# A fused transformer kernel on eight cores: the order of VectorE's, ScalarE's and TensorE's steps in the first two turns of a layer is changed

## The chip, the cores and the metric

The kernel runs on all 8 cores of one Trainium2 chip. The metric is the device time of the slowest core in microseconds. Each core computes the whole of the first three layers and its own part of what follows; the cores don't talk to each other.

## The reference, cut to what matters

Four layers of a linear attention with a feed-forward part, on 4096 tokens of 256 features (the attention sums run over all tokens), then a mixture of experts and a second block. The change lies in the four layers:

```python
for i in range(4):
    residual = x
    q, k, v = x @ Wq[i] + bq[i], x @ Wk[i] + bk[i], x @ Wv[i] + bv[i]
    Q, K = elu(q) + 1.0, elu(k) + 1.0
    KV, Ksum = sum_over_tokens(K * v), sum_over_tokens(K)
    V = Q * KV * (1.0 / (Q * Ksum + 1e-06))
    a = gelu(gelu(V @ Wo[i] + bo[i]))
    x = layer_norm(a + residual)
    residual = x
    h = gelu(x @ W1[i] + b1[i])            # 256 -> 1024
    x = layer_norm(gelu(h @ W2[i] + b2[i]) + residual)
```

## The kernel before

Data lie with features on the partitions (two chunks of 128) and tokens in the free dimension. Layers 0 to 2 cut the 4096 tokens into 9 tiles: tile 0 and tile 8 of 256 tokens, the others of 512. Layer 3 has 2 tiles, of 320 and 512 tokens. Full precision is had by splitting each operand into a high and a low part: a product of one 128-row output takes six matmuls (`products`, lines 121, 122 and 126), the last two of which read the low part of the moving operand.

A layer has three stages. In `project` all keys, values and queries are made and summed up into `tot`. Then comes a `prologue`, which brings tile 0 through attention, and then one `turn` per tile. Turn j makes the feed-forward of tile j and, beside it, the attention of tile j + 1 (`attn`), the values `V` of tile j + 2 (`v`) and the last norm of tile j - 1 (`norm`).

Every engine has its own hand-written order, and semaphores tie them together. In a turn:

- VectorE makes `V` in two halves. `denominator` is one instruction (line 1011), `quotient` a reciprocal and a multiply (lines 1017, 1019). `sum_a` adds the residual into `ga` (line 1028), `measure_a` takes statistics (lines 211 to 218), `norm_a` normalises (line 223), `rest_a` makes the low part `x_l` of the attention's result (line 1043). The same with `_b` is the last norm. `V` of tile 1 lies in the second half of `x1`, which the profile calls `x`.
- ScalarE copies `V` to its high part `v_h` (`v_high`, line 693), applies the two GELUs behind the attention product (`gelus_a`, lines 701 and 703), evacuates the norm into `x_h` and `x1` (`evac_norm_a`, lines 709 and 712), and makes two GELUs per hidden product, `hf` and `h_h` (`hidden`, lines 747 and 750).
- GpSimd makes the low parts `v_l` (line 573) and `h_l` (line 595) and the root of the norms (line 230).
- TensorE runs through steps n = 0 to 10 of a turn: hidden product n (`first_product`), from step 3 on output product n - 3 (`second_product`, lines 887 to 891), and at given steps the attention product (`product_a`), the transposes of `ga` to tokens (`tokens_a`, line 135) and back to channels (`channels_a`, line 142). `attention_steps(j)` gives those three steps.

Hidden products use two PSUM banks in turn, so product n waits for the GELUs of product n - 2:

```python
if ffn > 0 or n >= R_BANK:
    pe.wait_ge(s["h_s"], q + 1 - R_BANK)
```

In the prologue of ScalarE both copies of tile 1's `V` stand last, just ahead of turn 0 and its first `hidden`. TensorE's matmuls on the identity (line 149) fill waits in the prologue and compute nothing that is used.

Of the kernel before, what the change touches and what calls it, by code (L numbers as in the profile page):

```python
# [105 lines left out]
def wait(eng, sem, count):  # L106

    if count > 0:
        eng.wait_ge(sem, count)
# [265 lines left out]
def layers(nc, m, io):  # L375

    ctx = ExitStack()
    with ctx:
# [35 lines left out]
        def tiles(L):  # L414

            return TILES if L < LAYERS - 1 else WINDOW_TILES
# [12 lines left out]
        def g_of(L, t):  # L429
            return NL * L + t  # L430
# [60 lines left out]
        def vec(L, name, c, table=None):  # L491
            a = L * LCOLS + LAYER_COLS[name] + c
            return (m.prm if table is None else table)[:, a:a + 1]
# [4 lines left out]
        def parts(L, j):  # L498

            n = len(tiles(L))  # L500
            return [t if 0 <= t < n else None for t in (j + 2, j + 1, j, j - 1)]

        def attention_steps(j):

            return {0: (1, 3, 7), 1: (2, 5, 7)}.get(j, (0, 4, 6))

        def last_norm_steps(j):

# [2 lines left out]
        def values_in(L, j):  # L511

            n = len(tiles(L))
            steps = {0: [(2, 0, 3)], 1: [(2, 1, 1), (3, 0, 5), (3, 1, 7)]}.get(j, [(j + 2, 0, 3), (j + 2, 1, 7)])
            return [x for x in steps if x[0] < n]

        def query_in(L, j):
# [94 lines left out]
        def _(act):  # L612
# [3 lines left out]
            def gelu_f2(L, t):  # L616
                a, w = tiles(L)[t]
                g = g_of(L, t)
                act.wait_ge(s["w2_mm"], FC * (g + 1))

                wait(act, s["back_b"], g)
                for c in range(KC):
                    e = act.activation(f2[:, c, 0:w], ps[:, 2 + c, 0:w], ACT.Gelu_apprx_tanh, bias=vec(L, "b2", c))
                e.then_inc(s["f2_s"], 1)

            def evac_norm_b(L, t):
                a, w = tiles(L)[t]
                act.wait_ge(s["back_b"], g_of(L, t) + 1)
                for c in range(KC):
                    e = act.activation(xcur[:, c, a:a + w], ps[:, 6 + c, 0:w], ACT.Identity, bias=vec(L, "ln2_b", c), scale=vec(L, "ln2_s", c))  # L630
                e.then_inc(s["evac_b"], 1)
# [63 lines left out]
            def gelus_a(L, t):  # L695
                w, g = tiles(L)[t][1], g_of(L, t)

                wait(act, s["back_a"], g)
                for c in range(KC):
                    act.wait_ge(s["wo_mm"], KC * g + c + 1)  # L700
                    act.activation(ga[:, c, 0:w], ps[:, 4 + c, 0:w], ACT.Gelu_apprx_tanh, bias=vec(L, "bo", c)).then_inc(s["g1_s"], 1)
                act.wait_ge(s["g1_s"], KC * (g + 1))
                act.activation(ga[:, :, 0:w], ga[:, :, 0:w], ACT.Gelu_apprx_tanh).then_inc(s["g2_s"], 1)
# [34 lines left out]
            def turn(L, j):  # L738
                v, attn, ffn, norm = parts(L, j)
                g = g_of(L, j)  # L740

                def hidden(n):
                    w, q = tiles(L)[ffn][1], g * FC + n
                    act.wait_ge(s["w1_mm"], q + 1)

                    wait(act, s["h_l_s"], q + 1 - R_HF)
                    act.activation(hf[:, n % R_HF, 0:w], ps[:, n % R_BANK, 0:w], ACT.Gelu_apprx_tanh, bias=vec(L, "b1", n))  # L747

                    wait(act, s["w2_mm"], q + 1 - R_HH)
                    act.activation(h_h[:, n % R_HH, 0:w], ps[:, n % R_BANK, 0:w], ACT.Gelu_apprx_tanh, bias=vec(L, "b1", n)).then_inc(s["h_s"], 1)  # L750

                if norm is not None:
                    gelu_f2(L, norm)
                for n in range(FC):
                    hidden(n)
                    if n == {0: 1, 1: 3}.get(j, 1) and attn is not None:
                        gelus_a(L, attn)
                    if n == 7 and attn is not None:
                        evac_norm_a(L, attn)
                    if n == 7 and norm is not None:  # L760
                        evac_norm_b(L, norm)
                    for t, c, after in values_in(L, j):
                        if n == after:
                            v_high(L, t, c)
                if j == NL - 2 and L < LAYERS - 1:

                    act.wait_ge(s["q_mm"], KC * NL * (L + 1))
                    act.wait_ge(m.stage_a_in, 16 * (L + 2))
                    act.activation(whi[:, 0:W_O], stage_a[:], ACT.Identity).then_inc(s["next_hi"], 1)
# [150 lines left out]
        def _(dve):  # L920
# [81 lines left out]
            def denominator(L, v, c):  # L1002
                a, w = tiles(L)[v]
                h, out = KC * g_of(L, v), room_of_v(v)[:, c, 0:w]
                if c == 0:
                    dve.wait_ge(s["tot_s"], L + 1)
                    dve.wait_ge(s["q_done"], g_of(L, v) + 1)
                if v != 1:

                    wait(dve, s["v_l_s"], KC * value_before(L, v) + (c + 1 if v else 0))  # L1010
                dve.tensor_scalar(out, Q[:, c, a:a + w], tot[:, c:c + 1], 1e-6, ALU.mult, ALU.add).then_inc(s["den_s"], 1)

            def quotient(L, v, c):
                a, w = tiles(L)[v]
                h, out = KC * g_of(L, v), room_of_v(v)[:, c, 0:w]
                dve.wait_ge(s["den_s"], h + c + 1)
                dve.reciprocal(out, out).then_inc(s["rec_s"], 1)  # L1017
                dve.wait_ge(s["rec_s"], h + c + 1)
                dve.scalar_tensor_tensor(out=out, in0=Q[:, c, a:a + w], scalar=tot[:, KC + c:KC + c + 1], in1=out, op0=ALU.mult, op1=ALU.mult).then_inc(s["v_s"], 1)

            def value(L, v, c):
                denominator(L, v, c)
                quotient(L, v, c)
# [6 lines left out]
            def measure_a(L, t):  # L1030
                g, w = g_of(L, t), tiles(L)[t][1]
                dve.wait_ge(s["tr_a"], g + 1)
                statistics(dve, ps, 4, w, s["st_a"], s["ag_a"], s["var_a"], g + 1, m.stats_a, m.mv_a, m.veps_a, 1e-6)

            def norm_a(L, t):
                dve.wait_ge(s["rs_a"], g_of(L, t) + 1)
                normalise(dve, ps, 4, tiles(L)[t][1], yn_a, m.mv_a, m.rstd_a).then_inc(s["nm_a"], 1)

            def rest_a(L, t):
                w, r = tiles(L)[t][1], t % 2  # L1040
                for c in range(KC):
                    dve.wait_ge(s["evac_a"], KC * g_of(L, t) + c + 1)
                    dve.tensor_tensor(x_l[:, r, c, 0:w], x1[:, r, c, 0:w], x_h[:, r, c, 0:w].bitcast(F32), ALU.subtract).then_inc(s["x_l_s"], 1)  # L1043

            def prologue(L):
                value(L, 0, 0)
                value(L, 0, 1)
                value(L, 1, 0)
                sum_a(L, 0)
                measure_a(L, 0)  # L1050
                denominator(L, 1, 1)
                norm_a(L, 0)
                quotient(L, 1, 1)
                rest_a(L, 0)

            def turn(L, j):
                v, attn, ffn, norm = parts(L, j)
                if j == 0:
                    if v is not None:
                        value(L, v, 0)  # L1060
                    sum_a(L, attn)
                    measure_a(L, attn)
                    norm_a(L, attn)
                    rest_a(L, attn)
                    return
                sum_b(L, norm)
                if j == 1 and attn is not None:
                    value(L, attn, 1)
                if v is not None and j > 1:
                    value(L, v, 0)  # L1070
                measure_b(L, norm)
                if j == 1:
                    norm_b(L, norm)
                    if v is not None:
                        value(L, v, 0)
                if attn is not None:
                    sum_a(L, attn)
                if j > 1:
                    norm_b(L, norm)
                if attn is not None:  # L1080
                    measure_a(L, attn)
                    norm_a(L, attn)
                if v is not None:
                    value(L, v, 1)
                if attn is not None:
                    rest_a(L, attn)
                if query_in(L, j) is not None:
                    query(L, query_in(L, j))
# [1143 lines left out]
```

## Time and profile before

| | us |
|---|---|
| median of the 3 runs shown | 1657.82 |
| lowest and highest of them | 1555.47, 1661.45 |
| the profiled execution | 1546.84 |
| its span, slowest core (core 1) | 1545.2 |
| span of the fastest core | 1540.5 |
| TensorE busy | 1394.6 (90%) |
| VectorE busy | 946.7 (61%) |
| ScalarE busy | 909.9 (59%) |
| GpSimd busy | 702.5 (45%) |

The trace is of one execution. Its times count from the first instruction of core 1. A span is from the first instruction to the last, and 1.6 us of the execution lie around it. The profiled execution lies 9 us below the lowest of the runs and 111 us below their median.

### The profile page before, as it was taken

How to read it: one execution, taken by the hardware profiler on the slowest of the kernel's cores; microseconds unless marked ns; L12 is line 12 of the kernel's file. 1: busy time of each engine (PE TensorE's matmuls, PEld its weight loads, DVE VectorE, ACT ScalarE, POOL GpSimd, SP SyncE). 2: the span in 40 equal slices, each digit the busy share in tenths (PEclk: the TensorE clock that was granted, in tenths of full speed). 3: DMA queues.
4: the chain of work that ended last, by engine and by line, in shares of the span. 5: the costliest groups of instructions: out<-in, count | busy, mean ns of one | idle time of the engine just before them, and what ended most of it. 6: DMA issues, size and time to landing. Idle time of an engine off the chain costs nothing. (4 is left out here: it accounts for less than half of the span.)

```text
span 1545.2 us, 23323 instructions; the slowest of 8 cores (1540.5 to 1545.2 us)
## 1 busy us (share of the span) xinstructions
PE 1394.6 (90%) x7165; PEld 1166.9 (76%) x7165; DVE 946.7 (61%) x1760; ACT 909.9 (59%) x1486; POOL 702.5 (45%) x527
## 2 busy tenths in 40 slices
PE   6897999999987999998978999999788899986697
PEld 6776788888776888887767878887676887775575
DVE  6467688754667788645675887536743674845401
ACT  2785566665885656657865666657455676534111
POOL 2442456546424555545424556455343664305111
PEclk9998999999998999999999999999998999998799
DMA  7110000000110000000100000001401424040000
GB/s 213 55 62 1 1 1 1 1 1 1 50 34 1 1 1 1 1 1 15 52 18 1 1 1 1 1 1 28 130 6 42 130 91 109 20 140 1 1 1 14
DMA packets 15808, 47.56 MB, mean 31 GB/s; under 512 B 1204, under 2 KB 6716, under 8 KB 12872
## 3 DMA queue, kind: packets, MB, share of 16 engines
q1 hardware_dynamic: 15688, 46.07, 10.1%
q8 instruction: 62, 1.02, 0.3%
q14 instruction: 58, 0.48, 0.1%
HBM read 45.52 MB, written 0.55 MB: 30 GB/s over the span
## 5 line engine op out<-in xcount | busy, mean ns | idle before, releaser
L595 POOL TENSOR_TENSOR h_l<-hf,h_h 128x512 fp32r<-128x512 f32 (+2 forms) x232 | 280.8, 1219 | 218.9 <-ACT h_h L750 218.4
L121 PE MATMUL ps<-x_h,whi 128*128 128x512 f32 (+2 forms) x824 | 309.7, 381 | 13.4 <-ACT h_h L750 4.5
L747 ACT ACTIVATE hf<-ps,prm 128x512 f32<-128x512 f32 (+2 forms) x232 | 148.1, 639 | 279.1 <-PE ps L126 199.7
L122 PE MATMUL ps<-x_h,wlo 128*128 128x512 f32 (+2 forms) x824 | 300.4, 369 | 0.0
L126 PE MATMUL ps<-x_l,whi 128*128 128x512 f32 (+2 forms) x824 | 240.4, 373 | 25.4 <-DVE x_l L1043 19.4
L126 PEld LDWEIGHTS ps<-x_l,whi 128*128 128x128 f32 x824 | 149.4, 191 | 58.2 <-issue 32.0
L121 PEld LDWEIGHTS ps<-x_h,whi 128*128 128x128 f32 x824 | 157.1, 191 | 47.7 <-issue 22.9
L122 PEld LDWEIGHTS ps<-x_h,wlo 128*128 128x128 f32 x824 | 157.3, 191 | 23.4
L887 PE MATMUL ps<-h_h,whi 128*128 128x512 f32 (+2 forms) x464 | 170.1, 371 | 0.0
L888 PE MATMUL ps<-h_h,wlo 128*128 128x512 f32 (+2 forms) x464 | 168.5, 368 | 0.0
L1017 DVE RECIPROCAL V<-V 128x512 f32<-128x512 f32 (+2 forms) x50 | 146.0, 2921 | 5.2
L750 ACT ACTIVATE h_h<-ps,prm 128x512 fp32r<-128x512 f32 (+2 forms) x232 | 147.4, 635 | 0.0
L891 PE MATMUL ps<-h_l,whi 128*128 128x512 f32 (+2 forms) x464 | 133.6, 369 | 3.7 <-POOL h_l L595 3.7
L563 POOL TENSOR_TENSOR x_l<-xcur,x_h 128x1024 fp32r<-128x1024 f32 (+3 forms) x32 | 68.8, 2153 | 83.9 <-DVE x_h L934 83.9
L641 ACT ACTIVATE neg<-ps,nprm 128x512 f32<-128x512 f32 (+3 forms) x130 | 80.5, 642 | 43.3 <-PE ps L126 42.2
L573 POOL TENSOR_TENSOR v_l<-V,v_h 128x512 fp32r<-128x512 f32 (+2 forms) x50 | 61.2, 1227 | 96.5 <-ACT v_h L693 96.5
L887 PEld LDWEIGHTS ps<-h_h,whi 128*128 128x128 f32 x464 | 87.3, 188 | 15.9
L888 PEld LDWEIGHTS ps<-h_h,wlo 128*128 128x128 f32 x464 | 87.5, 189 | 15.1
L891 PEld LDWEIGHTS ps<-h_l,whi 128*128 128x128 f32 x464 | 83.6, 188 | 20.0 <-issue 4.3
L1043 DVE TENSOR_TENSOR x_l<-x,x_h 128x512 fp32r<-128x512 f32 (+2 forms) x58 | 44.0, 775 | 67.4 <-ACT x L712 67.3
L956 DVE SCALAR_TENSOR_TENSOR neg<-ps,neg 128x512 f32<-128x512 f32 (+3 forms) x72 | 42.6, 629 | 61.0 <-ACT neg L647 61.0
L230 POOL TENSOR_TENSOR rstd_a<-veps_a,minus_half 128x4 f32<-128x4 f32 (+2 forms) x37 | 36.0, 972 | 93.7 <-DVE veps_a L218 77.4
(330 smaller groups left out, 2972.8 us busy)
## 6 DMA issues: line engine op xcount, KB each, us to landing
xcur<-in_wmoe SPq DMA_DIRECT2D x9, 1024.0 KB, 6.3
stage_b<-in_wl SPq DMA_DIRECT2D x16, 320.0 KB, 3.1
wide<-in_wmoe SPq DMA_DIRECT2D x5, 1024.0 KB, 6.1
xt<-in_x SPq DMA_DIRECT2D x8, 512.0 KB, 7.5
stage_b<-in_wl SPq DMA_DIRECT2D x16, 256.0 KB, 2.8
xcur<-in_wf SPq DMA_DIRECT2D x4, 1024.0 KB, 11.4
wide<-in_wmod SPq DMA_DIRECT2D x2, 1536.0 KB, 13.7
stage_a<-in_wl SPq DMA_DIRECT2D x4, 768.0 KB, 5.4
```

Source lines behind the costliest of these rows:

```text
L121: pe.matmul(out, wh, mh, start=start and i == 0, stop=False)
L122: pe.matmul(out, wl, mh, start=False, stop=False)
L126: mm = pe.matmul(out, wh, ml, start=False, stop=stop and i == k - 1)
L563: pool.tensor_tensor(lo[:, :, 0:w], xcur[:, :, a:a + w], hi[:, :, 0:w].bitcast(F32), ALU.subtract).then_inc(s["xa_l_s"], 1)
L595: pool.tensor_tensor(h_l[:, n % R_HH, 0:w], hf[:, n % R_HF, 0:w], h_h[:, n % R_HH, 0:w].bitcast(F32), ALU.subtract).then_inc(s["h_l_s"], 1)
L641: act.activation(out[:, c, 0:w], ps[:, bank + c, 0:w], ACT.Relu, bias=vec(L, bias, c, nprm), scale=-1.0).then_inc(done, 1)
L747: act.activation(hf[:, n % R_HF, 0:w], ps[:, n % R_BANK, 0:w], ACT.Gelu_apprx_tanh, bias=vec(L, "b1", n))
L750: act.activation(h_h[:, n % R_HH, 0:w], ps[:, n % R_BANK, 0:w], ACT.Gelu_apprx_tanh, bias=vec(L, "b1", n)).then_inc(s["h_s"], 1)
L887: pe.matmul(ps[:, 2 + c, 0:w], wh, h_h[:, n % R_HH, 0:w], start=n == 0, stop=False)
L888: pe.matmul(ps[:, 2 + c, 0:w], wl, h_h[:, n % R_HH, 0:w], start=False, stop=False)
L891: mm = pe.matmul(ps[:, 2 + c, 0:w], weight(whi, W_2, n, D, c), h_l[:, n % R_HH, 0:w], start=False, stop=n == FC - 1)
L1017: dve.reciprocal(out, out).then_inc(s["rec_s"], 1)
```

## The change

Four orders are changed. In the prologue VectorE makes the rest of tile 0 ahead of the last quotient of tile 1. In turn 0 it makes the denominator of the second half of tile 2's `V` between statistics and norm of tile 1, and the quotient between norm and rest; before, all of it was in turn 1. ScalarE's and GpSimd's copies of that half move from step 1 of turn 1 to step 7 of turn 0. TensorE's attention steps go from (1, 3, 7) to (2, 4, 8) in turn 0 and from (2, 5, 7) to (0, 4, 7) in turn 1, and ScalarE's GELUs behind the attention product from step 1 to 2 and from 3 to 1.

```diff
         def attention_steps(j):
 
-            return {0: (1, 3, 7), 1: (2, 5, 7)}.get(j, (0, 4, 6))
+            return {0: (2, 4, 8), 1: (0, 4, 7)}.get(j, (0, 4, 6))
...
         def values_in(L, j):
 
             n = len(tiles(L))
-            steps = {0: [(2, 0, 3)], 1: [(2, 1, 1), (3, 0, 5), (3, 1, 7)]}.get(j, [(j + 2, 0, 3), (j + 2, 1, 7)])
+            steps = {0: [(2, 0, 3), (2, 1, 7)], 1: [(3, 0, 5), (3, 1, 7)]}.get(j, [(j + 2, 0, 3), (j + 2, 1, 7)])
             return [x for x in steps if x[0] < n]
...
                     hidden(n)
-                    if n == {0: 1, 1: 3}.get(j, 1) and attn is not None:
+                    if n == {0: 2}.get(j, 1) and attn is not None:
                         gelus_a(L, attn)
...
                 norm_a(L, 0)
+                rest_a(L, 0)
                 quotient(L, 1, 1)
-                rest_a(L, 0)
...
                     measure_a(L, attn)
+                    if v is not None:
+                        denominator(L, v, 1)
                     norm_a(L, attn)
+                    if v is not None:
+                        quotient(L, v, 1)
                     rest_a(L, attn)
                     return
                 sum_b(L, norm)
-                if j == 1 and attn is not None:
-                    value(L, attn, 1)
```

VectorE, the end of the prologue of layer 0 (`x_l` is the rest of tile 0, `x` is `V` of tile 1):

```order
 L1011 TENSOR_SCALAR x<-wide,tot 128x512
 L223 TENSOR_SCALAR ga<-ps,mv_a,rstd_a 128x256 x2
+L1043 TENSOR_TENSOR x_l<-x,x_h 128x256 x2
 L1017 RECIPROCAL x<-x 128x512
 L1019 SCALAR_TENSOR_TENSOR x<-wide,tot,x 128x512
-L1043 TENSOR_TENSOR x_l<-x,x_h 128x256 x2
```

The rest has moved ahead of the reciprocal and the multiply.

VectorE, turn 0 of layer 0 from the statistics of tile 1 on, before:

```order
L218 TENSOR_SCALAR veps_a<-mv_a 128x4
L223 TENSOR_SCALAR ga<-ps,mv_a,rstd_a 128x256 x4
L1043 TENSOR_TENSOR x_l<-x,x_h 128x512 x2
L939 TENSOR_TENSOR f<-f,x 128x2x256
L1011 TENSOR_SCALAR V<-wide,tot 128x512
L1017 RECIPROCAL V<-V 128x512
L1019 SCALAR_TENSOR_TENSOR V<-wide,tot,V 128x512
```

and in the changed kernel:

```order
L218 TENSOR_SCALAR veps_a<-mv_a 128x4
L1011 TENSOR_SCALAR V<-wide,tot 128x512
L223 TENSOR_SCALAR ga<-ps,mv_a,rstd_a 128x256 x4
L1017 RECIPROCAL V<-V 128x512
L1019 SCALAR_TENSOR_TENSOR V<-wide,tot,V 128x512
L1043 TENSOR_TENSOR x_l<-x,x_h 128x512 x2
L939 TENSOR_TENSOR f<-f,x 128x2x256
```

The second half of tile 2's `V` now stands around the norm of tile 1 and ahead of its rest.

TensorE, turn 1 of layer 0 from the end of its first hidden product on, with the semaphores waited for, before:

```order
L126 MATMUL ps<-x_l,whi 128x512 [waits x_l_s]
L126 MATMUL ps<-x_l,whi 128x512
L121 MATMUL ps<-x_h,whi 128x512 [waits h_s]
L122 MATMUL ps<-x_h,wlo 128x512
L121 MATMUL ps<-x_h,whi 128x512
L122 MATMUL ps<-x_h,wlo 128x512
L126 MATMUL ps<-x_l,whi 128x512 x2
L135 MATMUL ps<-ident,f 128x128 [waits y2_s,su_nm]
```

and in the changed kernel:

```order
L126 MATMUL ps<-x_l,whi 128x512 [waits x_l_s]
L126 MATMUL ps<-x_l,whi 128x512
L121 MATMUL ps<-v_h,whi 128x512 [waits v_h_s,evac_a]
L122 MATMUL ps<-v_h,wlo 128x512
L121 MATMUL ps<-v_h,whi 128x512
L122 MATMUL ps<-v_h,wlo 128x512
L126 MATMUL ps<-v_l,whi 128x512 [waits v_l_s]
```

The attention product of tile 2 has moved ahead of hidden products 1 and 2 and of the transposes of tile 0.

## Rows read from the trace of the kernel before

**Rows 1.** The page, part 1: busy us (share of the span) xinstructions of each engine.

```profile
PE 1394.6 (90%) x7165; PEld 1166.9 (76%) x7165; DVE 946.7 (61%) x1760; ACT 909.9 (59%) x1486; POOL 702.5 (45%) x527
```

**Rows 2.** Spans of the cores, with the mean granted clock: the slowest.

```profile
core 1: 1545.2 us, clock 0.967
```

**Rows 3.** TensorE's waits, 112 to 1200 us: us in total, times, longest.

```profile
PE ps L126 <- DVE x_l L1043: 19.4, 8, 4.2
PE ps L121 <- ACT v_h L693: 15.2, 7, 2.7
PE ps L135 <- DVE ga L1028: 8.8, 8, 1.5
```

**Rows 4.** TensorE in order of time, layer 0: start, us, instruction [idle before <-releaser].

```profile
140.67 0.77 PE L126 MATMUL ps<-x_l,whi 128*128 128x256 f32 x2 [4.21 <-DVE x_l L1043]
...
150.61 1.06 PE L135 MATMUL ps<-ident,ga 128*128 128x128 f32 x8 [1.28 <-DVE ga L1028]
...
157.59 1.06 PE L142 MATMUL ps<-ident,ga 128*128 128x128 f32 x8 [0.22 <-DVE ga L223]
...
162.48 0.69 PE L126 MATMUL ps<-x_l,whi 128*128 128x512 f32 x2 [0.75 <-DVE x_l L1043]
...
168.98 0.47 PE L121 MATMUL ps<-v_h,whi 128*128 128x512 f32 x1 [2.57 <-ACT v_h L693]
...
176.53 0.40 PE L121 MATMUL ps<-x_h,whi 128*128 128x512 f32 x1
...
177.92 0.39 PE L887 MATMUL ps<-h_h,whi 128*128 128x512 f32 x1
...
182.11 1.04 PE L135 MATMUL ps<-ident,ga 128*128 128x128 f32 x8
```

**Rows 5.** VectorE in order of time, layer 0.

```profile
133.51 3.34 DVE L1017 RECIPROCAL x<-x 128x512 f32<-128x512 f32 x1
136.96 0.75 DVE L1019 SCALAR_TENSOR_TENSOR x<-wide,tot,x 128x512 f32<-128x512 f32 x1
137.63 2.89 DVE L1043 TENSOR_TENSOR x_l<-x,x_h 128x256 fp32r<-128x256 f32 x2
...
155.54 1.90 DVE L223 TENSOR_SCALAR ga<-ps,mv_a,rstd_a 128x256 f32<-128x256 f32 x4 [1.26 <-POOL rstd_a L230]
160.97 1.36 DVE L1043 TENSOR_TENSOR x_l<-x,x_h 128x512 fp32r<-128x512 f32 x2 [3.53 <-ACT x L712]
...
167.87 0.75 DVE L211 BATCH_NORM_STATS2 stats_b<-ps 128x6 f32<-128x256 f32 x2
...
176.12 0.75 DVE L1019 SCALAR_TENSOR_TENSOR V<-wide,tot,V 128x512 f32<-128x512 f32 x1
...
179.13 1.23 DVE L1028 TENSOR_TENSOR ga<-ga,xcur 128x1024 f32<-128x1024 f32 x1 [2.25 <-ACT ga L703]
```

**Rows 6.** ScalarE in order of time, end of the prologue and first GELU of layer 0.

```profile
135.39 1.02 ACT L712 ACTIVATE x<-ps,prm 128x256 f32<-128x256 f32 x2
...
137.86 0.63 ACT L693 ACTIVATE v_h<-x 128x512 fp32r<-128x512 f32 x1 [0.94 <-DVE x L1019]
141.53 0.48 ACT L747 ACTIVATE hf<-ps,prm 128x256 f32<-128x256 f32 x1 [3.04 <-PE ps L126]
```

**Rows 7.** GpSimd in order of time, layer 0.

```profile
137.06 3.18 POOL L573 TENSOR_TENSOR v_l<-x,v_h 128x512 fp32r<-128x512 f32 x2 [4.57 <-ACT v_h L693]
...
151.70 1.28 POOL L573 TENSOR_TENSOR v_l<-V,v_h 128x512 fp32r<-128x512 f32 x1
```

**Rows 8.** Busy time by stretch; the fraction behind POOL's entry is the granted clock.

```profile
141.00:146.00 5.00, 5.00 (x17) 4.23 (x17) 4.11 (x2) 2.31 (x5) 1.46 (x2) 0.50 0.02 3
146.00:148.00 2.00, 2.00 (x14) 1.78 (x13) 0.00 (x0) 0.76 (x2) 0.00 (x0) 0.93 0.00 0
170.00:174.00 4.00, 3.84 (x11) 2.96 (x11) 2.95 (x5) 0.00 (x0) 2.11 (x3) 0.57 0.01 4
```

**Rows 9.** TensorE in order of time, layer 3, turn 0.

```profile
1127.08 0.87 PE L126 MATMUL ps<-x_l,whi 128*128 128x320 f32 x2 [3.97 <-DVE x_l L1043]
```

## The prediction

> **What bounds the kernel now.** I read the busy shares first: TensorE is busy for 90% of the span and no other engine for more than 61% [rows 1], so time can only come from the gaps of TensorE. The waits of TensorE over the four layers come next [rows 3]: the longest are for `x_l` from VectorE (19.4 us, 8 times), for `v_h` from ScalarE (15.2 us, 7 times), and for `ga` from `sum_a` (8.8 us, 8 times). The rows of layer 0 in order of time put them in one place, the prologue and the first two turns [rows 4]. In turn 0 TensorE stands 4.21 us for the first tile's `x_l`, then 1.28 us for `ga` and 0.22 us for the norm. In turn 1 it stands 0.75 us for `x_l` and 2.57 us for `v_h` of tile 2. That is 9.0 us. The eight waits for `x_l` are two in each of the four layers; in layer 3, which has two tiles, the first is 3.97 us [rows 9].
>
> Waiting also costs speed. After the 4.21 us the granted clock is 0.50 from 141 to 146 us and 0.93 for the next two, so TensorE is at its 1.2 GHz level; after the 2.57 us it is 0.57 from 170 to 174 us [rows 8]. At half clock half of the time is lost: 2.5 us for the first stretch and some 1.5 us for the second. Layer 0 so loses 9.0 + 4.0 = 13.0 us here, and the four layers at most 52 us.
>
> **Step 1, the rest moved up (prologue).** Today the first tile's `x_l` stands behind a reciprocal of 3.34 us and a multiply of 0.75 us, and then takes 2.89 us for two pieces [rows 5]. Its input is ready when ScalarE's copies end at 136.4 [rows 6]. Moved up, it starts there. A piece of 512 columns takes 0.68 us where nothing is in its way (1.36 for two at 160.97) [rows 5], so two of 256 end near 137.0, and TensorE goes on at 137.15 and not at 140.67: **3.5 us off this wait**.
>
> What is late next: the quotient starts 3.5 us later and `V` of tile 1 is complete at 137.0 + 3.34 + 0.75 + gaps = 141.2, not at 137.7. ScalarE's two copies into `v_h` stand ahead of the first `hidden` in its order. Before, the second started at 137.86 and the first GELU found its product at 141.53 [rows 6]; now the copy runs from 141.3 to 142.0, and a pair of GELUs of some 0.85 us ends at 142.8. TensorE has two PSUM banks for hidden products, so it does products 0 and 1 by 138.2 and then needs that GELU for product 2, which the change has put ahead of the attention product. It stands from 138.2 to 142.9: **4.7 us added**. Two waits of 0.7 and 4.7 us replace one of 4.2.
>
> Such a gap lowered the clock before, so I take the same 2.5 us again. At best, if only some 1.5 us are lost (the second stretch's price), product 2 and the attention product of tile 1 end at 147.4, at worst at 148.8. Before, the same work would have ended near 147.7. This step gives between -0.3 and +1.1 us.
>
> **Step 2, attention a step later in turn 0.** The tokens of tile 1 wait for the GELUs and the sum behind the attention product. A block of six matmuls takes 1.40 us at 512 columns (176.53 to 177.92) [rows 4] and so 0.70 us at tile 0's 256. Three blocks and the wait of 1.28 lay behind the product, 3.4 us; now four blocks lie there, 2.8 us. It leaves 0.6 us: **0.7 us gained**. The channels come at the earliest 6.98 us after the tokens started (150.61 to 157.59) [rows 4]. Between them now lie the transposes (0.8 us) and seven blocks, 5.7 us, where eight blocks left 0.2: **1.0 us added**. The denominator of tile 2 runs on VectorE beside GpSimd's root, so it costs nothing; its cover is the norm's wait of 1.26 us for that root [rows 5], and without it 0.5 us would be added. Turn 0 then ends between 0.4 us earlier and 0.9 us later than today's 160.6 (four matmuls and the wait of 0.75 stand between that and 162.48 [rows 4]).
>
> **Step 3, the second value of tile 2 between norm and rest.** VectorE's norm ends near 157.8 to 159.0 and the quotient takes 4.2 us, to 162.0 to 163.3. Only then comes the rest of tile 1, 1.36 us for its two pieces, so `x_l` is complete at 163.4 to 164.7 where it was at 162.3. ScalarE's `v_h` copy also stands ahead of `gelu_f2` of tile 0, without harm: its sum is needed one product later. TensorE's first product of turn 1 waits about 0.5 us for `x_h` and 1.9 us for `x_l`, against 0.75: **1.6 us added**. The attention product of tile 2 now comes right behind it. `v_h` is there at 162.8 to 164.1 and `v_l` 1.28 us of GpSimd later [rows 7], at most 165.5, just as four of its matmuls are done: **2.6 us gained**, and the half-clock stretch of 1.5 us perhaps with it. The product ends at 167.1 to 169.5; today, less the two hidden products and four transposes that stood ahead of it, that is 170.3. Here the change is ahead by 0.8 to 3.2 us.
>
> **Step 4, the tokens of tile 2 at step 4, not 5.** VectorE's order in turn 1 is sum, statistics and norm of tile 0, first value of tile 3, then `sum_a`. The statistics need the transposes of tile 0, which now follow the attention product and hidden product 1. From statistics to the end of that value VectorE took 9.0 us (167.87 to 176.87), 8.1 without a held instruction of 1.1, and `sum_a` takes 1.23 [rows 5]. So the tokens can start 1.4 (hidden product 1) + 0.4 (four transposes) + 8.1 + 1.2 + 0.3 (hand-overs) = 11.4 us after the attention product. TensorE has six blocks of 1.40 us and the four transposes to do, 8.8 us. It stands **2.6 us** (0.5 of it for a GELU at block 4) where today it stands for none. The tokens end at 179.3 to 181.7. Today they start at 182.11 with two more blocks done [rows 4], which makes 180.1 for the end. Against today layer 0 is between -0.8 and +1.6 us; a half-clock stretch behind this wait would add 1.4, so the ends are -0.8 and +3.0. I take **+0.8 us**, nearer the lower end, as the +1.6 has a slow stretch of turn 1 in it already. Behind it channels and the turns after find the order of today.
>
> **The sum.** Three layers at +0.8 us are +2.4 us. Layer 3 has steps 1 and 2 only: 2.8 us come off its 3.97, about 0.4 come off the tokens, and the new waits are near 3 and 1 us, so I take +0.6 us with bounds of -1 and +2. Together **+3.0 us**, between 3 x -0.8 - 1 = -3.4 and 3 x 3.0 + 2 = +11. On the profiled execution (1546.84 us, span 1545.2 [rows 2]) that gives 1549.8. The runs shown for the kernel before are 1555.47, 1657.82 and 1661.45: the same program scatters by 106 us. I state the time against their median, 1657.82 + 3 = 1660.8, and the range has to reach down to where the profiled execution stands.
>
> **A rule weighed.** In the prologue the rest takes 2.89 us for 2 x 256 columns while GpSimd makes `v_l` from 137.06 to 140.24 [rows 5, 7], and 1.36 us for 2 x 512 with GpSimd idle. The Trainium skill, page SBUF — State Buffer, section Who interferes with whom, says that a VectorE instruction with two SBUF inputs and a GpSimd instruction that reads SBUF exclude each other, and the one that issues second waits for the whole of the first; these rows agree. By it the moved rest, which starts before GpSimd's first `v_l` of 137.06, keeps the short price that I use; at the row's own 2.89 us it and the quotient behind it would end 2.2 us later, and four layers would make +9 us and not +3.
>
> **Rivals.**
> (a) The rest of tile 1 is caught by `v_l`. It speaks against the change in turn 0: the quotient of tile 2 now directly releases `v_h` and so `v_l`, which can start before the rest's second piece. Then `x_l` is complete 1.28 us of `v_l` later [rows 7], 1.5 us with the gap, in three layers: +4.5, in all +7.5 us, 1665.3. Against it: `v_h` needs 0.65 us first, about as long as the first piece.
> By the Trainium skill's rule (SBUF — State Buffer, Who interferes with whom) this one happens whenever GpSimd issues first.
> (b) The waits shrink without the clock falling. The 4.7 us gap is split by 0.35 us of work and the gap of 2.6 us is gone, so both half-clock stretches could go, 4.0 us a layer less the 1.5 already credited: -2.5 x 4 = -10, in all -7 us, 1650.8. Against it: the new gaps are as long as the old ones.
> (c) Slower by over 2%. Turn 1 leaves VectorE and GpSimd behind, and the lag does not close: each later turn again stands for `sum_a` as in step 4. It decides if the 2.6 us wait recurs in the other turns, 7 a layer in 3 layers: 21 x (2.6 + 1.4) = +84 us at most, and half of them make +42, 1700. Against it: in turns 2 to 8 neither order changes and VectorE is busy for 61% of the span.
> (d) Faster by over 2%. It would need over 33 of the 52 us; that is, `V` of tile 1 arriving without holding ScalarE. The order of ScalarE forbids it. 1620.
> (e) The change moves waits and no time: each wait that goes comes back in full at the next semaphore, 1657.8. The exchange of step 1 speaks for it, the unequal terms of steps 3 and 4 against.
>
> **Chances.** My case 0.50, (a) 0.15, (b) 0.20, (e) 0.08, (c) 0.04, (d) 0.03. A measurement of this kernel can tell some 2% from no change. My case, (a), (b) and (e) all lie within 2%: 0.93; faster 0.03, slower 0.04. My case's own range is 1654 to 1669. The range on record runs from 1540 (the profiled execution less the 7 us of rival (b)) to 1672 (the highest run shown plus the upper bound of 11).
>
> **What would show it.** In layer 0 of the changed kernel: the wait for `x_l` after 136.2 below 1 us; a new wait of 4 to 5 us for `h_h` before product 2, with a clock of 0.5 behind it; a wait near 1 us for the norm of tile 1; 1.5 to 2.5 us for `x_l` at the start of turn 1; none or little for `v_h` of tile 2; and 2 to 3 us for `ga` in turn 1. I am wrong if the new wait for `h_h` is missing, if the turns after turn 1 show gaps, or if the half-clock stretches are gone.

## The result and the profile after

| | us |
|---|---|
| changed kernel, median of 22 runs | 1561.07 (1557.84 to 1674.99) |
| kernel before, median of 22 runs | 1547.49 (1544.5 to 1663.83) |
| changed against before | 1.0086, 95% interval 1.0071 to 1.0102 |
| predicted change | +3.0 us, bounds -3.4 and +11 |
| measured change (0.0086 x 1547.49) | +13.3 us |

The change makes the kernel 0.86% slower. Times above 1590 us, the 1657.82 that the prediction was stated against among them, are of slow executions (in those with a record of each core, four cores ran at a lower clock), and the comparisons leave them out.

The profiled execution of the changed kernel took 1573.08 us, and its cores spread from 1551.3 to 1571.5 us. The rows below are of cores 4 to 7 of it (median 1555.2 us, against 1559.8 for cores 0 to 3). Two rows of the spans:

```profile
core 1: 1571.5 us, clock 0.939
core 4: 1551.3 us, clock 0.963
```

The waits of TensorE in the prologue's end and the first two turns of layer 0, on core 4, come first (us in total, times, longest). The window is the same stretch of the program as in [rows 4].

```profile
PE ps L121 <- ACT h_h L750: 4.8, 2, 4.4
PE ps L135 <- DVE ga L1028: 3.8, 2, 3.3
PE ps L126 <- DVE x_l L1043: 1.9, 2, 1.3
PE ps L121 <- ACT x_h L709: 0.8, 2, 0.4
PE ps L142 <- DVE ga L223: 0.8, 1, 0.8
```

The same view of the kernel before, same core:

```profile
PE ps L126 <- DVE x_l L1043: 5.0, 2, 4.2
PE ps L121 <- ACT v_h L693: 2.6, 1, 2.6
PE ps L135 <- DVE ga L1028: 1.2, 1, 1.2
PE ps L121 <- ACT x_h L709: 0.4, 1, 0.4
PE ps L142 <- DVE ga L223: 0.2, 1, 0.2
```

The waits for `x_l` and `v_h` fell from 7.6 to 1.9 us, as meant. The first one for `h_h` and the one for `ga` took their place, and the sum went from 9.4 to 12.1 us: +2.7 us a layer. In order of time, TensorE on core 4 (start, us, instruction [idle before <-releaser]; compare [rows 4]):

```profile
138.69 0.47 PE L126 MATMUL ps<-x_l,whi 128*128 128x256 f32 x2 [0.62 <-DVE x_l L1043]
...
144.32 0.55 PE L121 MATMUL ps<-x_h,whi 128*128 128x256 f32 x1 [4.44 <-ACT h_h L750]
...
153.84 1.06 PE L135 MATMUL ps<-ident,ga 128*128 128x128 f32 x8 [0.57 <-DVE ga L1028]
...
160.64 1.07 PE L142 MATMUL ps<-ident,ga 128*128 128x128 f32 x8 [0.75 <-DVE ga L223]
...
165.96 0.69 PE L126 MATMUL ps<-x_l,whi 128*128 128x512 f32 x2 [1.30 <-DVE x_l L1043]
...
182.18 1.07 PE L135 MATMUL ps<-ident,ga 128*128 128x128 f32 x8 [3.26 <-DVE ga L1028]
```

Why the `h_h` wait is there stands in ScalarE's rows, same core. The second copy of tile 1's `V` waits 4.28 us for the quotient (`x L1019`) and the first GELU stands behind it, though its product was complete near 139.2. The second copy starts 4.9 us behind the first; in the kernel before it was 1.6 us (136.29 and the 137.86 of [rows 6]).

```profile
137.90 0.64 ACT L693 ACTIVATE v_h<-x 128x512 fp32r<-128x512 f32 x1
142.81 0.63 ACT L693 ACTIVATE v_h<-x 128x512 fp32r<-128x512 f32 x1 [4.28 <-DVE x L1019]
143.35 0.46 ACT L747 ACTIVATE hf<-ps,prm 128x256 f32<-128x256 f32 x1
```

VectorE's rows ahead of the 3.26 us wait, same core, answer to the last three of [rows 5]:

```profile
171.40 0.76 DVE L211 BATCH_NORM_STATS2 stats_b<-ps 128x6 f32<-128x256 f32 x2 [3.90 <-PE ps L135]
172.27 0.25 DVE L215 BATCH_NORM_AGGREGATE mv_b<-stats_b 128x2 f32<-128x6 f32 x2
172.62 1.11 DVE L218 TENSOR_SCALAR veps_b<-mv_b 128x2 f32<-128x2 f32 x1
...
179.63 1.26 DVE L1019 SCALAR_TENSOR_TENSOR V<-wide,tot,V 128x512 f32<-128x512 f32 x1
180.82 1.21 DVE L1028 TENSOR_TENSOR ga<-ga,xcur 128x1024 f32<-128x1024 f32 x1
```

`ga` itself was ready at 174.6 (ScalarE's last GELU over it, 173.53 and 1.06 us), but `sum_a` stood behind the value of tile 3 until 180.8.

**The clock.** TensorE's granted clock over the whole stretch from 137 to 192 us of layer 0, in the changed kernel on core 7 (the fraction behind POOL's entry):

```profile
137.00:192.00 55.00, 42.90 (x236) 36.02 (x237) 35.95 (x53) 27.86 (x51) 24.19 (x23) 0.94 0.00 1
```

The same view of the changed kernel on core 6, the whole stretch and two pieces of it:

```profile
137.00:192.00 55.00, 43.30 (x222) 36.23 (x221) 36.36 (x53) 26.01 (x48) 24.48 (x23) 0.88 0.00 1
162.00:170.00 8.00, 6.48 (x20) 4.92 (x21) 3.71 (x5) 3.94 (x7) 2.69 (x2) 0.79 0.00 1
181.00:187.00 6.00, 4.56 (x18) 4.06 (x19) 3.27 (x11) 0.56 (x1) 0.18 (x1) 0.72 0.00 0
```

The whole stretch in the kernel before, core 7:

```profile
137.00:192.00 55.00, 45.99 (x248) 39.12 (x248) 37.38 (x53) 30.06 (x53) 26.27 (x24) 0.94 0.00 1
```

A mean of 0.94 over 55 us is 6.6 us at the lower of the two levels (1.2 and 2.4 GHz); unrounded it is 6.8 us. Core 7 has the same in both kernels. Core 6 of the changed kernel has 0.88 and so 13.2 us (0.94 before), with two stretches more, one behind the waits of 0.4 and 1.3 us (0.79 from 162 to 170) and one behind the 3.3 us (0.72 from 181 to 187); core 4 has none in these. Which waits are followed by half clock differs from core to core and layer to layer.

The time from the prologue's channels of one layer to those of the next puts both together. It is read off the rows of line 142 that wait for `ga L223` in each prologue, cores 4 to 7, lowest and highest:

| kernel | layer 0 | layer 1 | layer 2 |
|---|---|---|---|
| before | 330.8 to 331.5 | 330.8 to 331.3 | 322.1 to 322.3 |
| changed | 333.6 to 336.1 | 334.0 to 335.9 | 325.6 to 328.0 |

The means differ by 3.2, 3.7 and 4.5 us, 11.4 us together; the change costs most of its time in these three layers. Of the 11.4, three times 2.7 us (8.1) are waits, 0.3 is a longer `x_l` wait in layer 2, and 3.0 are left for half clock. The granted clock bears this out: over the three layers a core has 29.1 us at the lower level before and 37.5 in the changed kernel, means of cores 4 to 7. Layer 3 and all behind it add 0.9 to 1.3 us on these cores. Another 0.5 us lies ahead of layer 0's channels. That makes 13.0 us, and the spans of these cores differ by as much (1554.8 against 1541.7 us in the mean).

### The profile page after: what moved, and what is told of

The parts are those of the page before. It is cut to its first block and busy times, and to the rows that moved or that the text cites. A ratio compares the mean times of both kernels' runs of the same rounds, so it can differ in the third digit from the quotient of the medians.

```text
span 1571.5 us, 23323 instructions; the slowest of 8 cores (1551.3 to 1571.5 us)
## 1 busy us (share of the span) xinstructions
PE 1413.9 (90%) x7165; PEld 1187.0 (76%) x7165; DVE 941.5 (60%) x1760; ACT 909.1 (58%) x1486; POOL 698.9 (44%) x527
## 5 line engine op out<-in xcount | busy, mean ns | idle before, releaser
L121 PE MATMUL ps<-x_h,whi 128*128 128x512 f32 (+2 forms) x824 | 317.8, 390 | 32.2 <-ACT h_h L750 22.8
L122 PE MATMUL ps<-x_h,wlo 128*128 128x512 f32 (+2 forms) x824 | 307.1, 377 | 0.0
L126 PE MATMUL ps<-x_l,whi 128*128 128x512 f32 (+2 forms) x824 | 244.7, 379 | 11.5 <-DVE x_l L1043 6.5
L121 PEld LDWEIGHTS ps<-x_h,whi 128*128 128x128 f32 x824 | 162.7, 197 | 67.9 <-issue 43.3
L126 PEld LDWEIGHTS ps<-x_l,whi 128*128 128x128 f32 x824 | 153.8, 197 | 43.8 <-issue 17.2
L122 PEld LDWEIGHTS ps<-x_h,wlo 128*128 128x128 f32 x824 | 163.1, 198 | 23.6
L1043 DVE TENSOR_TENSOR x_l<-x,x_h 128x512 fp32r<-128x512 f32 (+2 forms) x58 | 35.8, 630 | 74.3 <-ACT x L712 74.1
## 6 DMA issues: line engine op xcount, KB each, us to landing
wide<-in_wmod SPq DMA_DIRECT2D x2, 1536.0 KB, 15.3
```

The source lines that it names most:

```text
L121: pe.matmul(out, wh, mh, start=start and i == 0, stop=False)
L122: pe.matmul(out, wl, mh, start=False, stop=False)
L126: mm = pe.matmul(out, wh, ml, start=False, stop=stop and i == k - 1)
```

## The experiments

Each kernel's ratio is of its runs to those of the kernel before on the same chip. The kernel before had a median near 1555 us beside e1 to e7 and near 1547 us beside e8, e9 and the changed kernel, but a lowest run of 1544.5 to 1545.2 us each time. So ratios from different chips are hard to set against each other, and lowest runs or medians are given where it matters. "Layers" are the times defined above, on cores 4 to 7 if nothing else is said.

**One half of the change alone.** The kernel before, with the prologue's edit:

```diff
                 norm_a(L, 0)
+                rest_a(L, 0)
                 quotient(L, 1, 1)
-                rest_a(L, 0)
```

> The kernel before with one edit: the rest of tile 0 ahead of the last quotient of tile 1. Theory (each wait is exchanged, the cost of the change lies in turns 0 and 1): the wait for x_l of 4.21 us falls to about 0.6, and TensorE then waits 4 to 5 us for v_h and v_l of tile 1 ahead of the attention product, so the time stays within 0.2% of before. Rival (the prologue's edit costs the time, since it holds ScalarE and with it the first GELUs): 3 us a layer slower, ratio 1.006 or more.

Ratio 1.0001 (0.9955 to 1.0047). TensorE in layer 0, core 3:

```profile
139.50 0.48 PE L126 MATMUL ps<-x_l,whi 128*128 128x256 f32 x2 [0.62 <-DVE x_l L1043]
...
144.50 0.77 PE L121 MATMUL ps<-v_h,whi 128*128 128x512 f32 x1 [3.81 <-ACT v_h L693]
```

4.21 us became 0.62 + 3.81 = 4.43: `V` of tile 1 is late by what the rest took ahead of it. Layers 0 and 1 take 331.0 to 332.3 and 331.0 to 331.4 us, in the mean 0.3 and 0.1 us more than before. So the wait is exchanged, as the theory had it, but not without side effects. On core 5 turn 1 of layer 0 begins 27.2 us behind the prologue's channels and not 25.9, and this is won back as the clock no longer falls behind the 2.7 us wait for `v_h` in turn 1. Layer 2 takes 324.5 to 324.6 us on three of the four cores (322.4 on the fourth) where it took 322.2. Those three have one more stretch at the lower level, in a late turn whose orders the edit does not touch. Core 5, this kernel and then the kernel before, granted clock 0.66 and 1.00:

```profile
1036.00:1041.00 5.00, 5.00 (x32) 5.00 (x31) 1.56 (x6) 1.45 (x5) 1.66 (x3) 0.66 0.00 0
```

```profile
1036.00:1041.00 5.00, 5.00 (x45) 5.00 (x44) 1.98 (x9) 2.43 (x7) 2.23 (x4) 1.00 0.00 0
```

The interval of the ratio, 7 us to either side, can't tell these 2 us from none.

The other half, the changed kernel with the rest behind the quotient again:

```diff
                 norm_a(L, 0)
-                rest_a(L, 0)
                 quotient(L, 1, 1)
+                rest_a(L, 0)
```

> The changed kernel with the prologue's edit taken back: the rest of tile 0 behind the quotient again. Theory: x_l waits 4.2 us again, the 4.44 us for h_h go, the other waits of the changed kernel stay (0.6, 0.75, 0.4, 1.3, 0.4 and 3.3 us), which is 10.9 against 9.0 us before: 2 us a layer and a part of the half-clock time, ratio 1.005 to 1.009. Rival (the prologue costs the time): ratio within 0.2% of 1.

Ratio 1.0059 (1.0029 to 1.0090), inside the expected 1.005 to 1.009. Layers take 333.0 to 333.5, 333.8 to 335.7 and 324.4 to 326.6 us. TensorE's waits in the stretch, core 5, the two longest groups:

```profile
PE ps L126 <- DVE x_l L1043: 5.5, 2, 4.2
PE ps L135 <- DVE ga L1028: 3.8, 2, 3.3
```

Turns 0 and 1 carry most of the loss: with the prologue as before, the 3.3 us for `ga` are still there, and the three layers together take 9.1 us more than in the kernel before (11.4 in the changed kernel).

**The wait for `ga` taken away.** The changed kernel, VectorE's order in turn 1:

```diff
                 if j == 1:
                     norm_b(L, norm)
-                    if v is not None:
-                        value(L, v, 0)
                 if attn is not None:
                     sum_a(L, attn)
+                if j == 1 and v is not None:
+                    value(L, v, 0)
```

> The changed kernel with sum_a of tile 2 ahead of the first value of tile 3 in turn 1. If the order of VectorE makes the 3.27 us wait for the tokens of tile 2, it goes: 3.3 us and the half clock behind it in three layers, 10 to 15 us, ratio 0.999 to 1.002. Rival (the wait is passed on): v_h of tile 3 comes 1.2 us later and the statistics of tile 2 wait for the value, so that the channels or the hidden products of turn 1 stand instead and the ratio stays above 1.006.

Ratio 0.9997 (0.9971 to 1.0023). The expected 10 to 15 us came. The tokens of tile 2 in layer 0, core 3, wait for nothing:

```profile
179.19 1.03 PE L135 MATMUL ps<-ident,ga 128*128 128x128 f32 x8
```

The `h_h` wait of 4.4 us stays (4.8 us in two in the stretch, as in the changed kernel). Layer 0 takes 330.0 to 330.3 us. Layer 2 takes 322.2 to 324.6 us, up to 2.4 more than in the kernel before, which evens out what layers 0 and 1 gain. So undoing one order of VectorE in turn 1 takes the loss away: an order which the change made matter and did not touch.

**Half clock by itself.** The changed kernel with matmuls on the identity in its two long waits; their result is not used:

```diff
+                    if j == 0 and n == R_BANK:
+                        keep_busy(pe, ps, 6, ident, 34)
                     if n < FC:
                         first_product(n)
...
                         if n == at_tokens:
+                            if j == 1:
+                                pe.wait_ge(s["g1_s"], KC * (g_of(L, attn) + 1))
+                                pe.wait_ge(s["g2_s"], g_of(L, attn) + 1)
+                                keep_busy(pe, ps, 4, ident, 25)
                             tokens_a(L, attn)
```

> The changed kernel with matmuls on the identity, whose result nothing uses, in its two long waits: 34 ahead of hidden product 2 of turn 0 and 25 ahead of the tokens in turn 1. The waits stay as long as they are, but TensorE is busy in them. If half-clock time is part of the loss: the clock stays at 1.0 in turns 0 and 1, 6.8 to 13.6 us of half clock a layer go, 3.4 to 6.8 us of time, in four layers 14 to 25 us: ratio 0.993 to 1.000. Rival (only the waits count): ratio stays at 1.0086.

Ratio 1.0021 (0.9988 to 1.0055), a little above the expected upper end of 1.000. Its twin is the kernel before with the same filling:

```diff
+                    def rest():
+                        if j == 0:
+                            keep_busy(pe, ps, 6, ident, 32)
+                        pe.wait_ge(s["x_l_s"], KC * (g + 1))
...
                         if n == at_product:
+                            if j == 1:
+                                pe.wait_ge(s["evac_a"], KC * g_of(L, attn))
+                                keep_busy(pe, ps, 4, ident, 19)
                             product_a(L, attn)
```

> The kernel before with matmuls on the identity in its two long waits (32 inside hidden product 0 of turn 0, ahead of its x_l part, 19 ahead of the attention product of turn 1). It is the twin of e3_fill: neither has half-clock time in turns 0 and 1, so only the waits differ, 9.0 us a layer here and 11.7 there. Theory: half clock costs the kernel before 3.4 us a layer, which go (ratio 0.991 to 0.994), and e3_fill stands 2.7 us a layer, 8 to 11 us in all, above this kernel. Rival (the added waits are free and the change loses by the clock alone): this kernel and e3_fill lie within 3 us.

Ratio 0.9918 (0.9882 to 0.9954), median 1540.89 us. The stretch in e3_fill and in its twin, core 7 each:

```profile
137.00:192.00 55.00, 49.33 (x311) 42.55 (x310) 39.22 (x53) 29.12 (x53) 25.17 (x24) 1.00 0.01 1
```

```profile
137.00:192.00 55.00, 50.84 (x314) 44.01 (x315) 40.42 (x53) 31.71 (x57) 26.12 (x24) 1.00 0.00 1
```

Both run at full clock, and on this core layer 0 takes 331.0 and 328.15 us: 2.85 us apart. Before filling it was 330.8 for the kernel before, so its 6.8 us at half clock cost 2.65 us here; in the mean of cores 4 to 7 (layer 0 without core 5, whose row is missing) the filling took 2.6, 1.9 and 2.6 us off the three layers, as half clock came back in later turns of some of them. With both at full clock the waits alone remain: in layers where the clock is 1.0 throughout, 330.9 to 331.1 against 328.2 us. The 2.7 us of waits counted in the rows are the 2.8 us of time, and the rival (the clock alone, the two kernels within 3 us) falls. The expected distance of 8 to 11 us was missed by the ratios, which lie 1.03% or 16 us apart; the lowest runs, 1546.04 and 1536.22 us, lie 9.8 us apart. In layer 2 the distance is 2.8 us where both have the same half-clock time (322.4 on core 4 against 319.6) and 4.3 to 5.4 us on the other cores, where e3_fill has twice as much of it, in turns that were not filled.

**The wait for `h_h` taken away.** From e4_sum_first: the second copy of tile 1's `V` goes from the prologue's end behind GELU pair 2 of turn 0, on ScalarE and GpSimd, and attention follows:

```diff
-            return {0: (2, 4, 8), 1: (0, 4, 7)}.get(j, (0, 4, 6))
+            return {0: (4, 6, 9), 1: (0, 4, 7)}.get(j, (0, 4, 6))
...
-            steps = {0: [(2, 0, 3), (2, 1, 7)], 1:
+            steps = {0: [(1, 1, 2), (2, 0, 5), (2, 1, 7)], 1:
...
                 v_low(L, 1, 0)
-                v_low(L, 1, 1)
...
-                    if n == {0: 5, 1: 5}.get(j, 4) and attn is not None:
+                    if n == {0: 7, 1: 5}.get(j, 4) and attn is not None:
...
                 v_high(L, 1, 0)
-                v_high(L, 1, 1)
...
-                    if n == {0: 2}.get(j, 1) and attn is not None:
+                    if n == {0: 4}.get(j, 1) and attn is not None:
```

> e4_sum_first, and ScalarE's and GpSimd's copies of tile 1's second half moved from the end of the prologue to behind step 2 of turn 0, the attention product of turn 0 to step 4, tokens and channels to 6 and 9 (with the copies of tile 2, the GELUs and GpSimd's root moved to fit: steps 5, 4 and 7). If the order of ScalarE makes the 4.44 us for h_h, they go and about 3 us for the norm of tile 1 come: 3 us a layer below e4_sum_first, ratio 0.992 to 0.996. Rival (the chain of VectorE, quotient to rest of tile 1, sets the end of turn 0 whatever ScalarE does): ratio that of e4_sum_first, 0.999 to 1.001.

Ratio 0.9905 (0.9869 to 0.9942), median 1539.58 us. TensorE in layer 0, core 5:

```profile
138.42 0.47 PE L126 MATMUL ps<-x_l,whi 128*128 128x256 f32 x2 [0.62 <-DVE x_l L1041]
...
139.98 0.36 PE L121 MATMUL ps<-x_h,whi 128*128 128x256 f32 x1 [0.37 <-ACT h_h L748]
...
157.07 1.06 PE L142 MATMUL ps<-ident,ga 128*128 128x128 f32 x8 [2.88 <-DVE ga L223]
```

The 4.44 us are 0.37, and 2.88 us for the norm came, as expected. The channels start 20.0 us after TensorE's first hidden product of turn 0 (137.09), in the changed kernel 23.3 (160.64 - 137.36). Layers 0 and 1 take 327.3 to 329.8 and 327.1 to 328.8 us.

The same without the edit of e4_sum_first, `sum_a` again behind the value of tile 3:

```diff
                 if j == 1:
                     norm_b(L, norm)
+                    if v is not None:
+                        value(L, v, 0)
                 if attn is not None:
                     sum_a(L, attn)
-                if j == 1 and v is not None:
-                    value(L, v, 0)
```

> The changed kernel with the copies of tile 1's second half behind step 2 of turn 0 and the attention steps of turn 0 at 4, 6 and 9 as in e6_defer, but sum_a of tile 2 behind the first value of tile 3 as in the changed kernel. The 4.44 us for h_h go and some 3 us for the norm come, the 3.3 us for ga in turn 1 stay: ratio 0.998 to 1.002, as far below 1.0086 as e6_defer is below e4_sum_first. Rival (the two waits are one chain, so that removing one alone moves it into the other): ratio above 1.005.

Ratio 1.0044 (1.0027 to 1.0062): above the expected range and below the rival's, so half of the expected gain is missing. The waits in the stretch, core 5:

```profile
PE ps L135 <- DVE ga L1026: 3.8, 2, 3.3
PE ps L142 <- DVE ga L223: 2.9, 1, 2.9
```

The wait for `ga` did not grow, so the two are no single chain. But layers 0 and 1 run from 330.5 to 335.5 us here, 5 us apart for the same waits. The granted clock tells them apart: 6.8 us at the lower level in the layers of 330.5 to 330.7 us, 17.2 us in those of 334.5 to 335.5. I had counted the waits and not that. Why it follows more of the same waits in one layer than in the next no run here shows.

**Filling on top.**

```diff
                     if j == 0 and n == R_BANK:
+                        keep_busy(pe, ps, 6, ident, 34)
```

is added to e4_sum_first (without the other filling of e3_fill):

> e4_sum_first with 34 matmuls on the identity ahead of hidden product 2 of turn 0. The half-clock time that is left (3.4 to 10.3 us a layer) goes, 1.7 to 5 us of time, and waits stay: ratio 0.989 to 0.994. If the clock did not matter here, 0.9997 as e4_sum_first.

Ratio 0.9903 (0.9869 to 0.9936), median 1541.56 us, as expected. Layers 0 and 1 of cores 6 and 7 take 327.5 to 329.2 us against 328.8 to 330.3 on them without the filling, and layer 2 takes 319.0 and 319.1 against 322.2 and 324.6. Cores 4 and 5 are left out: in this execution they were at the lower level for some 160 us on end from layer 0 into layer 1, which took 335.1 to 336.3 us each.

And in e6_defer, ahead of the norm's channels:

```diff
                         if n == at_channels:
+                            if j == 0:
+                                keep_busy(pe, ps, 6, ident, 22)
                             channels_a(L, attn)
```

> e6_defer with 22 matmuls on the identity in its longest wait, 2.9 us for the norm of tile 1 in turn 0. The 3.4 us of half clock that follow this wait in every layer go, 1.7 us of time a layer, 5 to 7 us in all: ratio 0.986 to 0.989, the best of the kernels here. If the clock does not matter there: 0.9905 as e6_defer.

Ratio 0.9955 (0.9938 to 0.9971), not 0.986 to 0.989. It ran on another chip than e6_defer, where the kernel before had a median of 1547.02 and not 1554.92 us. In absolute medians it is 1538.67 against 1539.58. Its layers 0 take 327.9 to 329.8 us, no less than those of e6_defer. The filling did close the wait (0.5 us left for the norm) and bought under a microsecond, less than the runs scatter: a miss for my number. The granted clock shows what became of it. In e6_defer 10 of the 12 layers (three on each of cores 4 to 7) have a stretch of half clock 21 to 26 us behind the prologue's channels, right behind this wait; in e8_defer_fill none has. But half clock came later instead: 10 of the 12 have a stretch 233 to 240 us behind the channels, against 7 in e6_defer. In sum a core has 23 us of it in the three layers, against 28, and the layers are no shorter for it. That the stretch taken away had cost little, as TensorE next waits 1.1 and 1.3 us for other engines in any case, would explain this and is not shown.

By the lowest runs e5_before_fill, e6_defer, e7_sum_fill and e8_defer_fill all lie at 0.994 of the kernel before (1535.81 to 1536.85 against 1544.84 and 1545.03 us). Which of the four is best the runs do not tell; that there is a gain, and of some 0.5% at the least, they do.

## Why the prediction was wrong

**The waits.** Each forecast wait came, all but one within 0.6 us. Forecast and measured, layer 0, core 4:

| wait of TensorE | forecast | measured |
|---|---|---|
| `x_l`, turn 0 | 0.7 | 0.62 |
| `h_h` ahead of product 2 | 4.7 | 4.44 |
| `ga`, turn 0 | 0.6 | 0.57 |
| norm, turn 0 | 1.2 | 0.75 |
| `x_h`, turn 1 | 0.5 | 0.37 |
| `x_l`, turn 1 | 1.9 | 1.30 |
| `v_h` of tile 2 | 0 | 0 |
| `h_h` at block 4, turn 1 | 0.5 | 0.41 |
| `ga`, turn 1 | 2.1 | 3.26 |
| sum (before: 9.0) | 12.2 | 11.7 |

**The failed step is the sum of a layer, +0.8 us; cores 4 to 7 show +3.2, +3.7 and +4.5.** Two things made it too small.

The first is the base of step 1. I set its two ends (147.4 and 148.8) against 147.7 us, the end of the same work on core 1 of the kernel before, 14.0 us behind its channels at 133.75. The clock of 0.50 and 0.93 in [rows 8], 0.62 from 141 to 148, is also that of core 1. On core 6, where the 4.2 us wait ended 1.6 us later, the same stretch has 0.76:

```profile
141.00:148.00 7.00, 5.70 (x23) 4.93 (x24) 5.66 (x4) 2.46 (x6) 2.33 (x3) 0.76 0.01 2
```

Core 1 was an exception: in 20 of 24 cases (8 cores, layers 0 to 2) the half clock there lasts 3.4 us and not 6.8, and the work ends 13.0 us behind the channels. The channels of tile 0 and the first matmul behind product 2 and the attention product, in the kernel before (core 5) and the changed one (core 4):

```profile
135.44 0.63 PE L142 MATMUL ps<-ident,ga 128*128 128x128 f32 x4 [1.53 <-DVE ga L223]
...
148.44 0.28 PE L121 MATMUL ps<-x_h,whi 128*128 128x256 f32 x1
```

```profile
135.36 0.63 PE L142 MATMUL ps<-ident,ga 128*128 128x128 f32 x4 [1.54 <-DVE ga L223]
...
150.27 0.28 PE L121 MATMUL ps<-x_h,whi 128*128 128x256 f32 x1
```

That is 13.0 and 14.9 us. In layers 0 to 2 of cores 4 to 7 it is 13.0 to 13.4 before and 13.8 to 15.3 changed, so step 1 costs 0.8 to 2.3 us and not -0.3 to +1.1. The forecast ends, 13.7 and 15.1 us behind the channels, were near; what they were compared with was 1 us too late. e3_fill and its twin, with no half clock there, need 12.5 and 11.5 us: 1.1 us of step 1 are wait, the rest is clock.

The second is what was credited on the way. The list of waits already said 12.2 - 9.0 = +3.2 us. I did not add it up. I carried end times from step to step and let half-clock time leave: in step 1 "if only some 1.5 us are lost", in step 3 "the half-clock stretch of 1.5 us perhaps with it". In the traces it moved and did not leave. In the first 52 us behind the channels, layers 0 to 2 of cores 4 to 7, the kernel before has 6.8 us of it in ten cases and some 10 in two; the changed kernel has 6.8 in nine, either all behind the 4.44 us wait or half there and half behind the 3.26, and 13.7 in three. e3_fill and its twin settle the split: with no half clock in either, the waits alone are 2.8 us a layer. The +0.8 should have been +2.7 from waits and between 0 and +3 from the clock, which for three layers is +8 to +17 us and holds the 11.4 measured there.

**Step 4, a size too small.** From statistics to the end of tile 3's value I took 8.1 us, leaving out what one held instruction of 1.1 us had cost. It is held again, and a second one with it: `L218` runs 1.11 us at 172.62 beside GpSimd's `h_l` (172.42, 1.29 us), and `L1019` 1.26 at 179.63 beside another (179.09, 1.26 us), where [rows 5] has 0.75. The stretch took 9.5 us, and the wait is 3.26 and not 2.1. The held instruction of the kernel before was no accident of one trace: on core 4 of the changed kernel `L218` takes 1.11, 1.12 and 1.12 us in layers 0 to 2.

**Step 2** was right in its first term, 0.7 us gained; its second came to 0.5 us (0.22 to 0.75) and not 1.0. **Step 3** gained the 2.6 us and paid 0.9 for it (1.30 + 0.37 against 0.75), where 1.6 was forecast.

**The sum over the kernel and the point.** Layer 3 and all behind it were +0.6 in the forecast; core 4 shows +0.9 (1551.3 - 1128.54 against 1542.9 - 1121.05). The recorded 1660.8 lies 99.7 us above the measured 1561.07, because the 1657.82 it was added to lies 110 us above the median of 22 runs. Beside the median of 22 runs, 1547.49, the same forecast is 1550.5, and 10.6 us low. That 1561.07 lies in the range of 1540 to 1672 says little for the forecast: the range is that wide because it has to hold both 1546.84 and 1661.45 for the kernel before. The sign, slower, was right, the size a quarter of what came.

**The rivals.** (a), the rest of tile 1 caught by `v_l`, did not happen in layer 0: the rest took 1.28 us for its two pieces at 164.53, and `v_l` began at 165.53. In layers 1 and 2 of core 5 it took 1.28 and 1.29 us. VectorE instructions that ran longer beside GpSimd were others, among them `L1019`. By the Trainium skill (SBUF — State Buffer, section Who interferes with whom) a VectorE instruction with two inputs in SBUF contends with a GpSimd instruction that reads SBUF. For `L1019` the rows of core 4 agree: 1.26 us at 179.63 beside `h_l`, 0.75 us at 163.86 with GpSimd idle. (b), less half clock, is false for the change and true of the filled kernels. (c), a lag that recurs in later turns, would have cost 42 us or more; with 11.4 us in three layers it is ruled out. (d) asked for `V` of tile 1 to arrive without holding ScalarE. e6_defer does this and gains, but 0.5 to 1% and not 2. (e), an exchange and nothing else, comes nearest to the prologue's edit alone, and even there layer 2 is 2 us longer on three of four cores.

## What to carry to other kernels

Add up the waits before and after as two lists, and do not credit half-clock time as gone because a wait is gone; here most of it came back behind another wait. Take the base of such a sum from several cores and layers: one core's first layer was 1 us off, more than the whole forecast for a layer. When work is put earlier on one engine, look at each engine whose order holds something unrelated right behind the result that becomes late (here the first GELU behind a copy, and `sum_a` behind a value): reordering those two places turned a loss of 0.9% into a gain (e6_defer, 0.9905 of a median of 1554.92 us; beside the 1547.49 us of the kernel before in the first table its 1539.58 us are 0.5% less).

## What the runs showed of the hardware that was not expected

Matmuls without a use, put into two waits of 4.2 and 2.6 us that were there anyway, kept the clock at full speed behind them and took 1.9 to 2.6 us off a layer of the kernel before (e5_before_fill, with no other edit 0.9918, 0.9882 to 0.9954; by the lowest runs 1536.22 against 1544.84 us, 0.994). But half clock can come back elsewhere: in e8_defer_fill no layer has it behind the filled wait, most have it later, and they are no shorter. With equal waits, layers 0 and 1 of one kernel differ by up to 5 us (e9_defer_alone, 330.5 to 335.5, with 6.8 to 17.2 us at the lower level), so one core's trace does not tell what the slowest of eight will take.
